# Graph network on one core: node stage in phases over all sixteen blocks, with centring folded into the products

## The edit

The sum of `o0` over the nodes is accumulated by the ScalarE evictions that make `o0` (`osum`), and only its 25 columns are added up. `y` is made in place of `xp` without the constant part of its bias. The product with `mn` that gave the mean, and the subtraction, become one product with `cmat` = I - `mn` and the addition of a column `cbias`; for the second normalisation the centring is put into the last weights (`cm2`, made once by a transpose and a product), so that the products `mean2` and the operation `dd2` fall away (the residual x1 has mean zero). `h1` moves from ScalarE to VectorE, and `r` falls away. Each step now runs over all 16 blocks before the next, written out without a loop; blocks j and j + 8 share a bank, so a product waits for the reader of the block 8 before it. `lg` and `rs` are made in place in `sq`. The scope of the edge loop's constants in the diff opens a second, empty stack: the constants themselves were and are in the first.

```diff
...
@@ -1080,6 +1090,7 @@
             inv = fs("inv", [P, 2, NT // 2])
             st = fs("st", [P, 10])
             parts = fs("parts", [P, 5])
+            osum = fs("osum", [P, NB])
 
             each = lambda name, n: [sem(f"{name}{i}") for i in range(n)]
             g_l, y_s = each("rows_gathered", G), each("y_stored", GN)
@@ -1091,16 +1102,17 @@
                 sem("upT_made"), sem("upT_copied"), sem("avT_made"), sem("avT_copied"), sem("o0_made"), sem("o0_copied"))
             st_d, st_a, st_pe = sem("stats_dve"), sem("stats_act"), sem("stats_pe")
 
-            MADE = {"pe": ("mean", "var", "z0", "z1", "z2", "mean2", "var2"),
-                    "act": ("r", "sq", "lg", "rs", "h0", "h1", "sq2", "lg2", "rs2"),
-                    "dve": ("y", "dd", "x1", "s0", "y2", "dd2", "o")}
+            MADE = {"pe": ("cy", "var", "z0", "z1", "z2", "var2"),
+                    "act": ("sq", "lg", "rs", "h0", "sq2", "lg2", "rs2"),
+                    "dve": ("y", "dd", "x1", "s0", "h1", "dd2", "o")}
             made_by = {e: sem(f"blocks_made_by_{e}") for e in MADE}
-
-            def wait_made(engine, name, i, j):
+            centre_made, centred_made = sem("centre_made"), sem("centred_made")
+
+            def wait_made(engine, name, j):
 
                 for e, names in MADE.items():
                     if name in names:
-                        engine.wait_ge(made_by[e], (i * len(names) + names.index(name)) * GN + (j + 1))
+                        engine.wait_ge(made_by[e], names.index(name) * NN + (j + 1))
 
             with ExitStack() as fin1:
                 f1 = lambda name, shape, dt=fp32: fin1.enter_context(nc.sbuf_tensor(name, shape, dt))
@@ -1206,7 +1218,8 @@
                                     .then_inc(eh_copied, 1)
                             for j in range(G):
                                 act.wait_ge(o0_made, i * G + (j + 1))
-                                f(o0[:, cols(i, j)], banks[j][:, 0:W1C], ACT.Copy).then_inc(o0_copied, 1)
+                                f(o0[:, cols(i, j)], banks[j][:, 0:W1C], ACT.Copy,
+                                  accum_out=osum[:, bass.ds(i * G + j, 1)]).then_inc(o0_copied, 1)
 
                         turns_of(act, NB // G, turn)
 
@@ -1265,23 +1278,21 @@
                 f2 = lambda name, shape, dt=fp32: fin2.enter_context(nc.sbuf_tensor(name, shape, dt))
                 junk = f2("junk", [P, 10 * ROWS_OK], bf16)
 
-                work = {k: f2(f"{k}_", [P, GN, CN]) for k in ("r", "y", "dd", "sq", "lg", "rs", "x1")}
-                work |= {"y2": work["r"], "h1": work["y"], "h0": work["dd"]}
+                work = {k: f2(f"{k}_", [P, NN, CN]) for k in ("dd", "sq", "x1")}
+                cmat, m2t, cm2 = f2("cmat", [P, P]), f2("m2t", [P, P]), f2("cm2", [P, P])
+                bcol, cbias = f2("bcol", [P, 2]), f2("cbias", [P, 2])
                 W = lambda k, j: work[k][:, j, :]
-                bank_of = lambda j: banks[j][:, 0:CN]
-
-                def ncols(i, j):
-                    return bass.ds(i * GN * CN + j * CN, CN)
+                bank_of = lambda j: banks[j % 8][:, 0:CN]
+                ncols = lambda j: slice(j * CN, (j + 1) * CN)
+
+                READS = {"cy": "dd", "var": "lg", "z0": "s0", "z1": "h1", "z2": "dd2", "var2": "lg2"}
 
                 with nc.Block() as block:
                     @block.sync
                     def _(sp):
-                        def turn(i):
-                            for j in range(GN):
-                                wait_made(sp, "o", i, j)
-                                sp.dma_start(out[:, ncols(i, j)], W("sq", j)).then_inc(y_s[j], 16)
-
-                        turns_of(sp, NN // GN, turn)
+                        for j in range(NN):
+                            wait_made(sp, "o", j)
+                            sp.dma_start(out[:, ncols(j)], W("sq", j)).then_inc(y_s[j % GN], 16)
                         for j in range(GN):
                             sp.wait_ge(y_s[j], 16 * (NN // GN))
 
@@ -1289,29 +1300,49 @@
                     def _(pe):
                         t = nc.tensor
 
-                        for k in range(2):
-                            pe.wait_ge(st_d, 1 + 2 * k)
-                            t.matmul(banks[k][:, 0:2], fold[:, :], st[:, 2 * k:2 * k + 2], start=True, stop=True).then_inc(st_pe, 1)
-
-                        def product(name, lhsT, after, src, i):
-                            for j in range(GN):
-                                wait_made(pe, after, i, j)
-                                t.matmul(bank_of(j), lhsT[:, :], W(src, j), start=True, stop=True).then_inc(made_by["pe"], 1)
-
-                        def turn(i):
-                            product("mean", mn, "y", "y", i)
-                            product("var", mn, "sq", "sq", i)
-                            product("z0", m0x, "x1", "x1", i)
-                            product("z1", m1, "h0", "h0", i)
-                            product("z2", m2, "h1", "h1", i)
-                            product("mean2", mn, "y2", "y2", i)
-                            product("var2", mn, "sq2", "sq", i)
-
-                        turns_of(pe, NN // GN, turn)
+                        t.transpose(banks[7][:, 0:P], m2[:, :], idn[:, :]).then_inc(centred_made, 1)
+                        pe.wait_ge(st_d, 1)
+                        t.matmul(banks[0][:, 0:2], fold[:, :], st[:, 0:2], start=True, stop=True).then_inc(st_pe, 1)
+                        pe.wait_ge(centred_made, 2)
+                        pe.wait_ge(centre_made, 1)
+                        t.matmul(banks[6][:, 0:P], m2t[:, :], cmat[:, :], start=True, stop=True).then_inc(centred_made, 1)
+                        pe.wait_ge(st_d, 3)
+                        t.matmul(banks[1][:, 0:2], fold[:, :], st[:, 2:4], start=True, stop=True).then_inc(st_pe, 1)
+
+                        pe.wait_ge(centre_made, 2)
+                        pe.wait_ge(centre_made, 3)
+                        t.matmul(banks[5][:, 0:2], cmat[:, :], bcol[:, :], start=True, stop=True).then_inc(st_pe, 1)
+
+                        before = None
+
+                        def product(name, lhsT, after, src):
+                            nonlocal before
+                            for j in range(NN):
+                                wait_made(pe, after, j)
+                                if j >= 8:
+                                    wait_made(pe, READS[name], j - 8)
+                                elif before:
+                                    wait_made(pe, READS[before], j + 8)
+                                t.matmul(bank_of(j), lhsT[:, :], src(j), start=True, stop=True).then_inc(made_by["pe"], 1)
+                            before = name
+
+                        of = lambda k: lambda j: W(k, j)
+                        pe.wait_ge(centred_made, 4)
+                        pe.wait_ge(st_d, 7)
+                        product("cy", cmat, "y", lambda j: xp[:, ncols(j)])
+                        product("var", mn, "sq", of("sq"))
+                        product("z0", m0x, "x1", of("x1"))
+                        product("z1", m1, "h0", of("sq"))
+                        product("z2", cm2, "h1", of("dd"))
+                        product("var2", mn, "sq2", of("sq"))
 
                     @block.scalar
                     def _(act):
                         f = nc.scalar.activation
+                        act.wait_ge(centred_made, 1)
+                        f(m2t[:, :], banks[7][:, 0:P], ACT.Copy).then_inc(centred_made, 1)
+                        act.wait_ge(centred_made, 3)
+                        f(cm2[:, :], banks[6][:, 0:P], ACT.Copy).then_inc(centred_made, 1)
 
                         act.wait_ge(st_d, 2)
                         ov = o0[:, :].rearrange("d (t p) -> d t p", p=P)
@@ -1326,41 +1357,27 @@
                         act.wait_ge(st_a, 6)
                         f(st[:, 6:7], st[:, 5:6], ACT.Exp, scale=-0.5).then_inc(st_a, 1)
 
-                        def each_block(name, after, fn, i):
-                            for j in range(GN):
-                                wait_made(act, after, i, j)
+                        def each_block(after, fn):
+                            for j in range(NN):
+                                wait_made(act, after, j)
                                 fn(j).then_inc(made_by["act"], 1)
 
-                        act.wait_ge(st_d, 6)
-
-                        def turn(i):
-                            for j in range(GN):
-                                if past(i):
-                                    wait_made(act, "o", i + (-1), GN - 1)
-                                f(W("r", j), xp[:, ncols(i, j)], ACT.Identity, bias=st[:, 9:10]).then_inc(made_by["act"], 1)
-                            for j in range(GN):
-                                if past(i):
-                                    act.wait_ge(y_s[j], i * 16)
-                                wait_made(act, "dd", i, j)
```

(67 more changed lines are left out.)

## The computation

```python
out = x @ W_self + upd                       # upd already multiplied by W_out
mu, var = out.mean(axis=0), out.var(axis=0)  # over all nodes
x = layernorm(x + (out - mu) * rsqrt(var + 1e-5) * gamma + beta)   # over the 64 features
h = relu(concat([agg, x]) @ W0 + b0)
h = relu(h @ W1 + b1)
x = layernorm(x + h @ W2 + b2)
```

## Where the time went without the edit

| | us |
|---|---|
| time before, median of 3 runs | 4953.81 |
| lowest and highest | 4952.58, 4956.01 |
| profiled execution, its own time | 4955.06 |
| span of its profile | 4953.1 |
| TensorE busy | 4700.8 (95%) |
| VectorE busy | 4062.8 (82%) |
| ScalarE busy | 3281.4 (66%) |
| node stage, from the last o0 tile (4821.31) to the end of the span | 131.8 |

### One profiled run, no edit

The page is one execution under the profiler, slowest core; times in us unless marked ns, Lnnn a source line. Parts: engine busy times, 40 slices in busy tenths (PEclk is TensorE's granted clock), DMA queues, the critical chain, the costliest instruction groups (busy, mean ns, idle before and its releaser), DMA issues. The chain is left out here.

```text
span 4953.1 us, 115236 instructions
## 1 busy us (share of the span) xinstructions
PE 4700.8 (95%) x35582; PEld 4437.3 (90%) x35582; DVE 4062.8 (82%) x5044; ACT 3281.4 (66%) x6495; POOL 3598.5 (73%) x3494
## 2 busy tenths in 40 slices
PE   6999999999999999999999999999999999998256
PEld 6899999999999999999999999999999999997243
DVE  4888888888888888888888888888888888886435
ACT  2566667777666666676776666666767766666127
POOL 3777777777777777777777777777777777773460
PEclk9999999999999999999999999999999999998578
DMA  8899999999999999999999999999999999996320
GB/s 220 184 220 219 217 216 217 217 217 215 218 216 217 215 218 217 215 218 216 218 214 219 216 215 217 217 217 215 218 216 217 214 219 217 215 217 147 92 63 27
DMA packets 679343, 1003.23 MB, mean 203 GB/s; under 512 B 105939, under 2 KB 364053, under 8 KB 679045
## 3 DMA queue, kind: packets, MB, share of 16 engines
q1 hardware_dynamic: 560740, 750.71, 69.1%
q0 software_dynamic: 112960, 242.16, 21.0%
q10 hardware_dynamic: 5600, 9.83, 0.7%
HBM read 823.43 MB, written 178.93 MB: 202 GB/s over the span
## 5 line engine op out<-in xcount | busy, mean ns | idle before, releaser
L830 PE MATMUL psum<-chi,zhi 128*128 128x256 f32 x7840 | 2193.1, 287 | 0.0
L833 PE MATMUL psum<-clo,zhi 128*128 128x256 f32 x7840 | 2116.8, 279 | 0.0
L532 POOL DMA_INDIRECT gx<-in_xg,idxs x1568 | 1693.8, 1080 | 474.7 <-issue 473.3
L537 POOL DMA_INDIRECT gq<-qtab,idxs x1568 | 1592.5, 1016 | 477.9 <-issue 477.6
L832 PE MATMUL psum<-chi,zlo 128*128 128x256 f32 x6272 | 1749.8, 279 | 0.0
L688 DVE TENSOR_TENSOR z<-psum,shb 128x1536 f32<-128x1536 f32 (+1 forms) x784 | 1132.5, 1486 | 428.6 <-PE psum L802 428.6
L830 PEld LDWEIGHTS psum<-chi,zhi 128*128 128x128 f32 x7840 | 1473.8, 188 | 2.0 <-issue 2.0
L833 PEld LDWEIGHTS psum<-clo,zhi 128*128 128x128 f32 x7840 | 1473.2, 188 | 0.0
L832 PEld LDWEIGHTS psum<-chi,zlo 128*128 128x128 f32 x6272 | 1179.5, 188 | 1.9 <-issue 1.9
L611 ACT ACTIVATE ot<-psum 128x400 f32<-128x400 f32 x784 | 399.3, 509 | 941.5 <-PE psum L860 940.1
L582 ACT ACTIVATE zhi<-z 128x1536 fp32r<-128x1536 f32 (+1 forms) x784 | 1007.5, 1285 | 1.6 <-DVE z L688 1.5
(11 more groups left out here) (210 smaller groups left out, 6273.5 us busy)
## 6 DMA issues: line engine op xcount, KB each, us to landing
shb<-in_shT SPq DMA_DIRECT2D x392, 640.0 KB
shb<-in_shT SPq DMA_DIRECT2D x392, 512.0 KB
rows<-ot SPq DMA_DIRECT2D x392, 416.0 KB
e<-in_eT SPq DMA_DIRECT2D x392, 128.0 KB
drow<-rankd SPq DMA_DIRECT2D x392, 128.0 KB
gx<-in_xg,idxs POOLq DMA_INDIRECT x1568
gq<-qtab,idxs POOLq DMA_INDIRECT x1568
qtab<-qs ACTq DMA_DIRECT2D x25, 256.0 KB, 6.0
```

Of the source, the lines that this page charges most:

```text
L532: nc.gpsimd.indirect_dma_start(out=gx[:, s, k, :], out_offset=None, in_=xg[:, :], in_offset=bass.IndirectOffsetOnAxis(ap=ids[:, k:k + 1], ...
L537: nc.gpsimd.indirect_dma_start(out=gq[:, s, k, :], out_offset=None, in_=qtab[:, :], in_offset=bass.IndirectOffsetOnAxis(ap=ids[:, TC + k:T ...
L830: mm(tpb[:, k, :], zhi[:, s, j, e], chi[:, j, :], start=(j == 0), stop=False)
L833: last = mm(tpb[:, k, :], zhi[:, s, j, e], clo[:, j, :], start=False, stop=(j == ST - 1))
```

## A guess before measuring

Node steps were a chain of 37 us, then 38.6 us bound by TensorE, then the last operations: 86, or 87.5 with restarts. Saving 22 us there and about 6.5 in statistics, about 28 of 4953.8, gave 4926 us, range 4916 to 4938.

## Timing with the edit

Run time stayed within half a per cent, down by 0.4%.

The changed kernel takes 4934.23 us (median of 6 runs, 4932.09 to 4935.42) against 4953.69 us for the kernel before (6 runs, 4951.84 to 4956.01): 19.5 us less, a ratio of 0.996 with a 95% interval of 0.9947 to 0.9973.

| us in the profiled execution | before | after | difference |
|---|---|---|---|
| start of the span to the end of the last o0 eviction | 4821.31 | 4825.60 | +4.29 |
| statistics, to the start of the first y | 19.63 | 12.63 | -7.00 |
| node steps, first y to the end of the last output operation | 109.33 | 91.78 | -17.55 |
| last stores, to the end of the span | 2.83 | 3.59 | +0.76 |
| span | 4953.1 | 4933.6 | -19.5 |

What follows compares the result with a forecast made beforehand.

Steps and rivals of the forecast that it cites:

- 38.6 us: Node steps, where TensorE binds: half of z0, z1, z2 and var2, 56 products at 0.69 us.
- Statistics: Before the first y: the 6.66 us reduction, alone on the path, becomes a 25-column sum; net about 6.5 us saved.
- Phases over 16 blocks: Node steps: 6 products instead of 7 and half the table loads; 109.3 us becomes 87.5, saving 22 us.
- 16 y at 0.56 us, 8.9; 16 dd at 0.5, 8.0: Start of the node steps: y 8.9 us, then dd 8.0 us, within the 37 us before TensorE binds.
- reserve of 1.5 us for restarts: Node steps: 1 to 2 us for half-clock restarts, most falling where VectorE binds; takes the sum from 86 to 87.5.
- The strongest way to slower: Node steps: gaps keep TensorE at half clock, 96 products at 1.33 us, 128 us; about 4980 us; chance of slower 0.02.
- The tail: Last stores: the stores of 16 blocks now end together and may add 0.5 us.

## Looking back

### Why the prediction was right, and where it was 8 us off

The kernel became faster by 19.5 us, and the forecast of 4926 us (a saving of 28) lies 8 us below the measured 4934.23. The direction and the mechanism held; one step was wrong and one was missing. By the stages of the two traces, the node steps ended 4.3 us above the forecast (91.78 for 87.5) and the edge loop was 4.3 us longer where no change was forecast; the statistics saved 0.5 us more than forecast and the tail cost 0.3 more. These errors add up to the 8 us. So the range held without one large error hiding another, though what the edge loop did was outside the forecast altogether.

**The main cause of the gain is the removed mean product on a path that is TensorE's.** From the ninth `z0`, which has to wait for a bank, to the last `var2` the chain of waits holds nothing but matmuls. With the second mean put back as a product over 16 blocks, and nothing else, that piece grew from 37.87 to 48.61 us and the kernel took 4945.04 us, 10.8 more. The forecast had put 38.6 us there, from 0.69 us a product. Each tested on its own, the second mean product (10.7 us of the node steps), the phases over 16 blocks (8.1) and the statistics (7.0 us of the time) add up to 25.8 us; the stages show 24.6 gained.

**Statistics: right.** It was said that the reduction of 6.66 us stood on the path alone and that about 6.5 us net would go. In the traces the stage fell from 19.63 to 12.63 us, and with the accumulated sum alone in the kernel before the time fell by 7.0 us, to 4947.39. The 25 accumulator reads of 0.19 us fall into time in which ScalarE waits for TensorE: with them the gathers of this stage took 135.1 us from the first to the last, without them 135.3.

**Phases over 16 blocks: right, the second part.** With the steps done in two turns of eight, but centred weights, the kernel took 4940.97 us, and the node steps 99.88 us in place of 91.78. Two turns have four more of the 1.28 us table loads, 5.1 us, and all eight stand on the chain that ended last, against two of four in the changed kernel. That this is most of the 8.1 us is argued and not tested.

The Trainium skill, "ScalarE: Activation LUTs", section "What ACT_TABLE_LOAD costs", gives about 1283 ns for a load and another 1380 ns of draining at a change of table set. The load of 1.28 us agrees; no drain shows here: the last square ended at 4861.29, the load began at 4861.31, and the first logarithm started at 4862.60, 1.29 us later.

**The step that failed: "16 y at 0.56 us, 8.9; 16 dd at 0.5, 8.0".** It took the first `dd` to follow the last `y` at once, with the first eight products already made beside `y`. The diff makes the first product wait for `cbias`, and the copy that makes it stands on VectorE behind the sixteenth `y`, though its input is ready within 1 us of the first. So TensorE idled 8.20 us, began at half clock, and the first `dd` came 10.8 us after the first `y` (4849.00 - 4838.23). From the first `y` to the ninth `z0` this took 43.6 us (4838.23 to 4881.79) where the forecast had 37. In place of the forecast's `dd`, load and logarithms, the chain there holds 23.59 us of TensorE, its 32 late products with `cmat` and for the variance; the forecast had let most restarts at half clock fall where VectorE binds, and this one stood on the path. With nothing but the copy moved behind the second `y`, the same stretch took 37.7 us, the node steps 85.89 us instead of 91.78, and the kernel 4928.55 us. The forecast has no term for this wait; its reserve of 1.5 us for restarts was not needed elsewhere.

**The step that was missing: the edge loop.** The forecast held the 4821 us before the statistics fixed, since no instruction of the edge loop changes. In the profile they are 4.3 us longer. The traces show where: at the loop's exit ScalarE waits for a gathered row that GpSimd fetched too late. The waits of the kernel after around the loop's exit (who waited for what: us in total, times, longest):

```profile
ACT signs L666 <- DMA grow<-in_dnow,rslot: 8.9, 2, 8.0
```

The kernel before has no such wait there. GpSimd's row gathers run 8.45 us later from about 600 us on; the 51st, in the kernel before and after:

```profile
2508.22 1.35 POOL L552 DMA_INDIRECT grow<-in_dnow,rslot  x1 [0.30 <-issue]
2516.67 1.02 POOL L560 DMA_INDIRECT grow<-in_dnow,rslot  x1 [0.30 <-issue]
```

At the same time TensorE is 5 us ahead until the exit (last transpose of attention scores in the loop at 4510.72 before and 4505.69 after). Of eight programs profiled, two had the early place (the kernel before, and it with the accumulated sum) and six the late one, among them the kernel before with an empty stack added and the changed kernel without it. Neither that empty stack nor the new node stage is needed for the late place; whether either one brings it, as all eight profiles would allow, or chance does, is open. How much of it is in the medians is open too: the sum of the stages, -7.0, -17.55 and +0.76, is -23.8, and the medians differ by 19.5.

**The strongest way to slower did not happen.** TensorE at half clock throughout would have given about 4980 us. The granted clock was 0.5 (1.2 GHz) through the long wait and for 3.5 us after it, 0.62 in the mean over the restart at `z0` (full for its first 0.6 us, then falling), and 1.0 (2.4 GHz) in the piece that binds. Stretches of the kernel after (from:to, length, then busy us and instructions of TensorE, weight load, VectorE, ScalarE and GpSimd, granted clock, share of the DMA engines and GB/s):

```profile
4838.20:4847.20 9.00, 0.56 (x2) 0.51 (x3) 8.92 (x18) 0.00 (x0) 0.00 (x0) 0.50 0.00 0
4847.20:4850.70 3.50, 3.48 (x6) 1.85 (x7) 1.07 (x2) 0.54 (x1) 0.00 (x0) 0.50 0.00 0
4850.70:4870.80 20.10, 20.09 (x60) 11.13 (x58) 9.07 (x15) 17.17 (x31) 0.00 (x0) 0.99 0.00 0
...
4873.90:4878.40 4.50, 4.47 (x8) 2.36 (x9) 4.50 (x10) 4.50 (x12) 0.00 (x0) 0.62 0.01 4
...
4881.80:4919.70 37.90, 37.84 (x112) 21.15 (x112) 26.79 (x47) 25.36 (x49) 0.00 (x0) 1.00 0.00 1
```

The restart at 4873.90 costs nothing further: the first eight `z0` end at 4881.26, and the second eight wait for VectorE, which makes `x1` until 4881.16 and only then frees a bank.

**The tail:** 0.5 us more was forecast for stores that end together, 0.76 was measured.

### What to carry to other kernels

Where one engine holds the chain without gaps, count its instructions: a step removed there is worth its full time (16 products, 10.7 us). In a diff, follow each new wait to the instruction that satisfies it and to its place in that engine's order; a small copy behind a long phase cost 5.9 us here and nothing when it stood 14 operations earlier. Stages that no edit touches can still move by several microseconds, as the edge loop did here by 4.3, so a gain of 20 us in 5000 is best read stage by stage.

### What was not expected of the hardware

**TensorE's clock after equal pauses.** The first `z0` of the second turn starts after 3.67 us of idle in the kernel before and after 3.68 us, in the same instructions, in the kernel before with the accumulated sum. Stretches around it, first the kernel before:

```profile
4910.80:4914.50 3.70, 0.03 (x2) 0.02 (x1) 0.65 (x2) 3.67 (x7) 0.00 (x0) 1.00 0.00 0
4914.50:4919.30 4.80, 4.80 (x10) 2.56 (x11) 4.80 (x11) 3.26 (x8) 0.00 (x0) 0.65 0.00 0
```

and the kernel before with the accumulated sum:

```profile
4900.45:4904.13 3.68, 0.00 (x1) 0.00 (x1) 0.63 (x2) 3.65 (x7) 0.00 (x0) 1.00 0.00 0
4904.13:4909.60 5.47, 5.47 (x16) 3.14 (x17) 5.47 (x12) 3.93 (x10) 0.00 (x0) 1.00 0.00 0
```

The granted clock is full during both pauses; once the products begin it falls in one execution and stays in the other, and the sixteen matmuls take 7.33 us or 5.64. Together with two shorter restarts in the first turn (7.74 against 8.61 us and 7.33 against 8.35) this makes the 3.5 us by which the node steps of these two differ.

The Trainium skill, "TensorE: Matmul & The Clock Gate", section "Part 1: The HAM clock gate", says that the number of slow matmuls at a kernel's start varies between runs of the same kernel. The 5.64 and 7.33 us above are of that kind, but at a restart in mid-kernel and in two programs; no run here shows the kernel's start varying.

**A table load before each logarithm phase and each exponential phase.** The steps hold two pairs of them, and each phase is preceded by a load of 1.28 us, so the order of phases, and not the number of blocks, sets the number of loads: four with phases over 16 blocks, eight with two turns.
